# Long LSTM stage: bias matmuls per bank, even filler count per step, and a tail that builds its sums with scaled identities on TensorE

### What does this kernel compute?

```python
def _L2_ffn_ref(x, W_ih, W_hh, b_ih, b_hh, W_lin, b_lin, fw_att, bw_att):
    def _lstm(x, W_ih, W_hh, b_ih, b_hh):
        x_proj = jnp.einsum('btd,gd->btg', x, W_ih) + b_ih + b_hh
        ...
        def step(carry, xp):
            h, c = carry
            gates = xp + h @ W_hh.T
            i, f, g, o = jnp.split(gates, 4, axis=-1)
            c = jax.nn.sigmoid(f) * c + jax.nn.sigmoid(i) * jnp.tanh(g)
            h = jax.nn.sigmoid(o) * jnp.tanh(c)
            return ((h, c), h)
        _, hs = jax.lax.scan(step, (h0, c0), jnp.swapaxes(x_proj, 0, 1))
        return jnp.swapaxes(hs, 0, 1)
    lstm_out = _lstm(x, W_ih, W_hh, b_ih, b_hh)
    logits = jnp.einsum('bth,lh->btl', lstm_out, W_lin) + b_lin
    g = jax.lax.stop_gradient(jnp.argmax(logits, axis=-1).astype(lstm_out.dtype))[..., None]
    w = g * lstm_out
    inc = jnp.cumsum(w, axis=1)
    prefix = inc - w
    suffix = inc[:, -1:, :] - inc
    return 2.0 * lstm_out + prefix * fw_att + suffix * bw_att
```

### What does the change do?

The recurrence: the bias goes in as one matmul of 512 columns per bank (gate), and the 16 pieces of `W_ihT` and the fillers are dealt out over 32 steps so that every step has 640 columns besides its gates: in each group of eight steps one has the bias and one filler, four have a piece and four fillers, three have five fillers. The chunk before the loop is filled by 4 bias matmuls and 16 pieces, without the 16 fillers that followed. The tail: the two logits become one (difference of the weights); mask and product are one operation; the sums are made by one `tensor_scalar`, and 2h - fw*w + sums is added up in PSUM by matmuls with scaled identities, which also turn it. VectorE works one sequence ahead.

```diff
 with Stage(nc) as inner:
     sb2 = lambda n, s: inner.enter_context(nc.sbuf_tensor("l_" + n, s, F32))
     sem = lambda n: inner.sem("l_" + n)
-    ones = sb2("ones", [1, PIECE * B])
+    ones = sb2("ones", [1, N])
     b_sum = sb2("b_sum", [1, 4 * D])
     zeros = sb2("zeros", [P, P])
     sig_if, gc = sb2("sig_if", [P, 2, B]), sb2("gc", [P, 2, B])
...
-            def piece(t, n, par):
-                gate, k, kind = n // 8, n % 8 // 2, n % 2
-                o = G[:, par, gate, k * P:(k + 1) * P]
+            def bias(gate, par):
+                pe.matmul(G[:, par, gate, :], b_sum[0:1, gate * D:(gate + 1) * D], ones[0:1, :],
+                          start=True, stop=False, skip_group_check=True)
+            def piece(t, gate, k, par):
                 cols = slice(gate * D, (gate + 1) * D)
-                if kind == 0:
-                    pe.matmul(o, b_sum[0:1, cols], ones[0:1, :], start=(k == 0), stop=False,
-                              skip_group_check=True)
-                else:
-                    pe.matmul(o, res["W_ihT"][:, cols], seq[:, bass.ds(t + k * PIECE + 1, PIECE), :],
-                              start=False, stop=False, skip_group_check=True)
-            def fill(n, s, par):
-                for _ in range(n):
-                    pe.matmul(G[:, par, s // 8, s % 8 // 2 * P:(s % 8 // 2 + 1) * P],
+                pe.matmul(G[:, par, gate, k * P:(k + 1) * P], res["W_ihT"][:, cols],
+                          seq[:, bass.ds(t + k * PIECE + 1, PIECE), :],
+                          start=False, stop=False, skip_group_check=True)
+            def fill(n, gate, par):
+                for i in range(n):
+                    pe.matmul(G[:, par, gate, i % 4 * P:(i % 4 + 1) * P],
                               zeros[:, :], res["W_ihT"][:, 0:P], start=False, stop=False,
                               skip_group_check=True)
...
                                     start=False, stop=True, skip_group_check=True)
                     if ready is not None:
                         ins.then_inc(ready, 1)
-                if more:
-                    piece(t - s + CHUNK, s, 1 - par)
-                fill(FILLERS, s, 1 - par)
+                gate, k = s // 8, s % 8 - 1
+                if more and k < 0:
+                    bias(gate, 1 - par)
+                    fill(1, gate, 1 - par)
+                elif more and k < CHUNK // PIECE:
+                    piece(t - s + CHUNK, gate, k, 1 - par)
+                    fill(FILLERS - 1, gate, 1 - par)
+                else:
+                    fill(FILLERS, gate, 1 - par)
             pe.wait_ge(started, 4)
-            for n in range(32):
-                piece(0, n, 0)
-            fill(16, 31, 0)
+            for gate in range(4):
+                bias(gate, 0)
+            for k in range(CHUNK // PIECE):
+                for gate in range(4):
+                    piece(0, gate, k, 0)
             chunks(pe, step)
         @block.scalar
...
 with Stage(nc) as inner:
     sb2 = lambda n, s: inner.enter_context(nc.sbuf_tensor("l_" + n, s, F32))
     c2 = lambda n, **k: Count(inner, nc, "l_" + n, **k)
-    wrep, ones = sb2("wrep", [P, 2, P]), sb2("ones_n", [P, N])
-    hc, h2 = res["front_zF"], [z[:, :, :].rearrange("p t d -> p (t d)") for z in res["front_z"]]
-    l0 = [sb2(f"l0{i}", [P, N]) for i in range(2)]
-    g, w, inc, pre = (sb2(n, [P, N]) for n in ("g", "w", "inc", "pre"))
-    suf = g
-    oF = [sb2(f"oF{i}", [P, N]) for i in range(2)]
-    rep = c2("rep", per=1)
-    hc_ready, logits_ready, l0_ready = c2("hc_ready"), c2("logits_ready"), c2("l0_ready")
-    ch = Chain(inner, nc, "l_sums", 5)
-    oF_ready, oF_turned, x_done = c2("oF_ready", credit=1), c2("oF_turned"), c2("x_done", credit=1)
-    LG = [[bank(0), bank(1)], [bank(2), bank(3)]]
-    OT = [bank(4), bank(5)]
+    wdif, ones = sb2("wdif", [P, P]), sb2("ones_n", [P, N])
+    wd, bd, fb = sb2("wd", [P, 1]), sb2("bd", [P, 1]), sb2("fb", [P, 1])
+    two_i, neg_fw = sb2("two_i", [P, P]), sb2("neg_fw", [P, P])
+    hc = [sb2(f"hc{i}", [P, N]) for i in range(2)]
+    w = [sb2(f"w{i}", [P, N]) for i in range(2)]
+    inc = [sb2(f"inc{i}", [P, N]) for i in range(2)]
+    sums = [sb2(f"sums{i}", [P, N]) for i in range(2)]
+    rest = [sb2(f"rest{i}", [P, 1]) for i in range(2)]
+    rep, setup = c2("rep"), inner.sem("l_tail_setup")
+    hc_ready, logits_ready = c2("hc_ready"), c2("logits_ready")
+    w_ready, inc_ready, rest_ready = c2("w_ready"), c2("inc_ready"), c2("rest_ready")
+    sums_ready = c2("sums_ready")
+    turned, x_done = c2("turned", credit=2), c2("x_done", credit=2)
+    LG, OT = [bank(0), bank(1)], [bank(4), bank(5)]
     with nc.Block() as block:
         @block.tensor
         def _(pe):
             def logits(b, q):
                 pe.wait_ge(hc_ready.sem, hc_ready.done(b))
-                for k in range(2):
-                    ins = pe.matmul(LG[q][k], wrep[:, k, :], hc[q][:, :], start=True, stop=True)
-                ins.then_inc(logits_ready.sem, 1)
+                pe.matmul(LG[q], wdif[:, :], hc[q][:, :], start=True, stop=True)\
+                    .then_inc(logits_ready.sem, 1)
             def main(b, q, nxt):
                 if nxt:
                     logits(*nxt)
-                pe.wait_ge(oF_ready.sem, oF_ready.done(b))
+                def term(src, matrix, first=False, last=False):
+                    for t in range(T):
+                        cols = slice(t * P, (t + 1) * P)
+                        ins = pe.matmul(OT[q][:, cols], src[q][:, cols], matrix[:, :],
+                                        start=(first and t == 0), stop=last, skip_group_check=True)
+                    return ins
                 pe.wait_ge(x_done.sem, x_done.freed(b))
-                for t in range(T):
-                    ins = pe.transpose(OT[q][:, t * P:(t + 1) * P], oF[q][:, t * P:(t + 1) * P],
-                                       res["ident"][:, :])
-                ins.then_inc(oF_turned.sem, 1)
-            pe.wait_ge(rep.sem, 2)
+                term(hc, two_i, first=True)
+                pe.wait_ge(w_ready.sem, w_ready.done(b))
+                term(w, neg_fw)
+                pe.wait_ge(sums_ready.sem, sums_ready.done(b))
+                term(sums, res["ident"], last=True).then_inc(turned.sem, 1)
+            pe.wait_ge(rep.sem, 1)
             run_front_and_main(pe, logits, main)
         @block.gpsimd
...
         @block.scalar
         def _(a):
             def copy(b, q):
+                a.wait_ge(turned.sem, turned.freed(b))
                 a.activation(hc[q][:, :], seq[:, 1:N + 1, b], ACT.Copy).then_inc(hc_ready.sem, 1)
-                a.activation(h2[q][:, :], seq[:, 1:N + 1, b], ACT.Copy, scale=2.0)
-                a.wait_ge(logits_ready.sem, logits_ready.done(b))
-                a.activation(l0[q][:, :], LG[q][0], ACT.Identity, bias=res["b_lin"][:, 0:1])\
-                    .then_inc(l0_ready.sem, 1)
             def main(b, q, nxt):
                 if nxt:
-                    a.wait_ge(oF_ready.sem, oF_ready.freed(b))
                     copy(*nxt)
             run_front_and_main(a, copy, main)
         @block.vector
         def _(v):
-            v.memset(ones[:, :], 1.0).then_inc(rep.sem, 1)
-            v.tensor_copy(wrep[:, :, :], res["W_linT"][:, :].unsqueeze(2).broadcast_to([P, 2, P]))\
-                .then_inc(rep.sem, 1)
-            v.wait_ge(rep.sem, 2)
+            v.memset(ones[:, :], 1.0)
+            v.tensor_tensor(wd[:, :], res["W_linT"][:, 1:2], res["W_linT"][:, 0:1], ALU.subtract)\
+                .then_inc(setup, 1)
+            v.tensor_tensor(bd[:, :], res["b_lin"][:, 0:1], res["b_lin"][:, 1:2], ALU.subtract)
+            v.tensor_tensor(fb[:, :], res["fw_att"][:, :], res["bw_att"][:, :], ALU.subtract)
+            v.tensor_scalar(two_i[:, :], res["ident"][:, :], 2.0, None, ALU.mult)
+            v.tensor_scalar(neg_fw[:, :], res["ident"][:, :], res["fw_att"][:, 0:1], -1.0,
+                            ALU.mult, ALU.mult)
+            v.wait_ge(setup, 1)
+            v.tensor_copy(wdif[:, :], wd[:, :].broadcast_to([P, P])).then_inc(rep.sem, 1)
+            v.wait_ge(rep.sem, 1)
+            def sums_of(b, q):
+                v.wait_ge(logits_ready.sem, logits_ready.done(b))
+                v.scalar_tensor_tensor(out=w[q][:, :], in0=LG[q], scalar=bd[:, 0:1], in1=hc[q][:, :],
+                                       op0=ALU.is_gt, op1=ALU.mult).then_inc(w_ready.sem, 1)
+                v.wait_ge(w_ready.sem, w_ready.done(b))
+                v.tensor_tensor_scan(inc[q][:, :], ones[:, :], w[q][:, :], 0.0, ALU.mult, ALU.add)\
+                    .then_inc(inc_ready.sem, 1)
+                v.wait_ge(inc_ready.sem, inc_ready.done(b))
+                v.tensor_tensor(rest[q][:, :], inc[q][:, N - 1:N], res["bw_att"][:, :], ALU.mult)\
+                    .then_inc(rest_ready.sem, 1)
+                v.wait_ge(rest_ready.sem, rest_ready.done(b))
```

(27 more changed lines are left out.)

### Where does the old version spend its time?

One profiled execution on the slowest core, in us unless ns is written; L12 is line 12 of the kernel. 1 busy time (PEld: TensorE's weight loads), 2 busy tenths in 40 slices (PEclk: granted clock), 3 DMA queues, 4 the chain that ended last, 5 costly groups with the idle time before them and its releaser, 6 DMA issues. The chain is left out here.

```text
span 5651.4 us, 91736 instructions
## 1 busy us (share of the span) xinstructions
PE 5326.9 (94%) x31154; PEld 4249.8 (75%) x31154; DVE 2521.0 (45%) x9324; ACT 2032.5 (36%) x5306; POOL 281.8 (5%) x396
## 2 busy tenths in 40 slices
PE   8899987889999799999999879998999998999999
PEld 5688855667777699999999747776555556888888
DVE  3455477775555322222222464443333434555555
ACT  1244344443333223333223345554333433333332
POOL 1000001100000100000000000000111110000000
PEclk9999999999999799999899889998665868999999
DMA  4000000000000000000000000000000000000000
GB/s 129 1 0 0 1 0 1 0 0 0 0 0 0 1 2 2 2 2 2 2 2 2 1 1 0 0 0 1 1 0 0 0 0 1 6 4 6 4 6 6
DMA packets 31686, 25.42 MB, mean 4 GB/s; under 512 B 4250, under 2 KB 28882, under 8 KB 30932
## 3 DMA queue, kind: packets, MB, share of 16 engines
q1 hardware_dynamic: 30052, 20.94, 1.2%
q10 hardware_dynamic: 1392, 1.38, 0.1%
HBM read 18.12 MB, written 4.19 MB: 4 GB/s over the span
## 5 line engine op out<-in xcount | busy, mean ns | idle before, releaser
L704 PEld LDWEIGHTS psum<-r_L_W,m_hF 128*128 128x128 f32 (+1 forms) x6144 | 760.6, 191 | 110.0 <-issue 45.9
L704 PE MATMUL psum<-r_L_W,m_hF 128*128 128x128 f32 (+1 forms) x6144 | 772.4, 275 | 12.3 <-ACT m_hF L765 12.3
L1501 PE MATMUL psum<-r_W_ihT,l_zeros 128*128 128x128 f32 x5152 | 714.5, 288 | 0.0
L1501 PEld LDWEIGHTS psum<-r_W_ihT,l_zeros 128*128 128x128 f32 x5152 | 642.5, 199 | 30.0 <-issue 2.0
L1508 PE MATMUL psum<-l_seq,r_W_hhT 128*128 (+1 forms) x4096 | 520.9, 260 | 10.7 <-issue 10.7
L1508 PEld LDWEIGHTS psum<-l_seq,r_W_hhT 128*128 128x128 f32 x4096 | 516.1, 198 | 12.1 <-issue 11.8
L1550 DVE TENSOR_TENSOR l_prods<-l_sig_if,l_gc 128x32 f32<-128x32 f32 x512 | 98.8, 193 | 817.3 <-ACT l_gc L1531 817.3
L862 DVE SCALAR_TENSOR_TENSOR m_acc<-psum,m_c,m_acc 128x128 f32<-128x128 f32 x1344 | 378.5, 345 | 175.5 <-PE psum L704 169.1
L193 PE MATMUL psum<-m_z_high,m_W_high 128*128 128x512 f32 (+1 forms) x1024 | 436.3, 426 | 15.2 <-DVE m_W_low L831 15.1
L760 ACT ACTIVATE m_gate<-psum 128x512 f32<-128x512 f32 (+1 forms) x384 | 228.8, 596 | 597.6 <-PE psum L193 596.0
L809 DVE TENSOR_TENSOR m_hF<-psum,m_gate 128x512 f32<-128x512 f32 (+1 forms) x384 | 263.0, 689 | 389.0 <-ACT m_gate L760 385.2
(11 more groups left out here) (260 smaller groups left out, 8175.5 us busy)
## 6 DMA issues: line engine op xcount, KB each, us to landing
r_X<-in_x SPq DMA_DIRECT2D x16, 256.0 KB, 4.3
out_x<-r_X SPq DMA_DIRECT2D x16, 256.0 KB, 2.2
r_L_W<-in_L_w1T SPq DMA_DIRECT2D x1, 1364.0 KB
r_L_W<-in_L_w3T SPq DMA_DIRECT2D x1, 1364.0 KB
r_adj_t<-in_adj_t ACTq DMA_DIRECT2D x1, 1024.0 KB, 6.0
r_L_W<-in_L_w2T SPq DMA_DIRECT2D x8, 128.0 KB
r_WihT<-in_WihT SPq DMA_DIRECT2D x1, 1024.0 KB
r_WhhT<-in_WhhT SPq DMA_DIRECT2D x1, 1024.0 KB
```

The lines of the kernel that those rows point to most:

```text
L704: ins = pe.matmul(Y[e % 2][:, t * P:(t + 1) * P], hF[e % 2 * C + j][0:size, t * P:(t + 1) * P], w["W2"][0:size, e, j, :], start=(j == 0), ...
L1501: pe.matmul(G[:, par, s // 8, s % 8 // 2 * P:(s % 8 // 2 + 1) * P], zeros[:, :], res["W_ihT"][:, 0:P], start=False, stop=False, skip_group ...
```

### How fast was the old version?

| what | value |
|---|---|
| three timed runs | 5647.69, 5652.14, 5683.85 us |
| profiled execution | span 5651.4 us; its own time is not listed apart from that |
| granted clock of the whole span (mean) | 0.922 of full |
| busy share: TensorE matmul, VectorE, ScalarE | 94%, 45%, 36% |
| the 512 steps of the recurrence | from 1920.4 to 3197.4 us |
| of them the last 32 (no pieces) | from 3130.0 to 3197.4 us |
| tail, 16 sequences | from 3197.4 to 3316.7 us (end of the last addition to `X`) |

### What happened to the run time?

The kernel now needs 12.7% more time.

The changed kernel takes 6369.89 us (median of 4 runs, 6346.92 to 6383.73) against 5649.91 us before (4 runs, 5617.9 to 5683.85): a ratio of 1.1266, 95% interval 1.1216 to 1.1316, so about 720 us slower. The profiled execution took 6372.6 us, its span is 6370.3 us.

A forecast was written before the change was run, and what follows sets the result against it. It took TensorE's queue to bound the recurrence's steps, except in the last chunk, where queue and ScalarE/VectorE chain end together. Sum: 5652 - 139 (recurrence) - 3 (ahead of the loop) - 18 (tail) = 5492 us, range 5435 to 5570.

The forecast's parts named there:

- 139 us saved in the recurrence: Recurrence: mean step falls from 2.52 to about 2.23 us, 480 x 0.29 = 139 us saved.
- 3 ahead of it: Ahead of the recurrence loop: some 3 us saved.
- 18 in the tail: Tail: 16 x 6.2 = 99 us plus a few, against 119 us before, some 18 us saved.
- which brings seven in eight to the load of the last chunk: Recurrence: 128 columns less in each of 480 steps gives seven in eight the last chunk's load, 2.11 us.
- The rival that came true: Recurrence: TensorE too idle, clock falls to 0.74, step 2.85 us, 158 us more, 5810 us; chance of slower 0.03.
- clock dips: Recurrence: with loop ends, they put the old mean step 0.14 us above the undisturbed value; 0.10 to 0.12 kept.
- the new step at 2.12 us: Recurrence: undisturbed step after the change, from the last chunk's 2.11 us, with bias steps given 0.1 us more.
- ahead of the last chunk h waits for TensorE: Recurrence: in steps other than the last chunk's, h waits for TensorE; a step with a piece takes about 2.38 us.
- Its ring of copy, logits and 12 matmuls: Tail: copy, logits and 12 matmuls between turned(b-1) and turned(b), 5.1 us at full clock, 8.7 at low.
- a mixed clock: Tail: between full and low clock, about 6.2 us per sequence against 7.3 before.

### Why was the prediction wrong?

The forecast was 5492 us, 158 us less than before, as the sum of 139 us saved in the recurrence, 3 ahead of it and 18 in the tail; measured were 6370 us, 720 more than before.

**The main cause.** The change leaves 640 columns of bias, projection and filler matmuls (fillers multiply zeros and only keep TensorE busy) beside the gates in 480 of the 512 steps of the recurrence, where there were 768: one matmul of 128 columns less. With what is left TensorE's clock, once it has fallen to 1.2 GHz, does not rise again, and it fell 22 us into the loop: 1966 of the recurrence's 1988 us ran at a granted clock of 0.50, against 102 of 1277 before. A step without bias then takes 3.84 us instead of 2.27. In the profiled executions the recurrence took 711.5 us more for it; attention, which the change does not touch, added 52.9, and the tail gave 34.9 back. Two runs show the cause from both sides: the old kernel with four fillers instead of five, and nothing else changed, took 6423.3 us with the clock at 0.50; the changed kernel with one filler more per step took 5738.67 us, with the clock at 0.86 in the mean of the recurrence. What of the filler counts, its columns, its weight load or the time that it takes, no run separates.

**The step that failed** is the one from the load of the last chunk to its rate, "which brings seven in eight to the load of the last chunk". The forecast took the last chunk, 32 steps with four gates and five fillers, which ran at a full clock and 2.11 us a step, as the rate that the other 480 steps would have. But that chunk was entered at the full clock, behind the heavier steps. The same chunk, with the same instructions, took 3.84 us a step at 0.50 in the changed kernel, where the clock came in low. A stretch that holds a clock is no proof that it can raise one. With one filler more in the steps of every other chunk alone, and a bias of 128 rows, the light chunks kept the full clock too, and the kernel took 5527.05 us.

**The rival that came true was named and mis-sized.** The forecast gave the fall of the clock 3 chances in 100 of a slower kernel, and 5810 us. It took for the loop 0.74, the mean of a tail whose clock goes up and down between 0.50 and 1.00; the loop went to 0.50 and stayed. And it thought of idle time as what would cost the clock. By its matmul records, whose ends are modelled, TensorE was hardly idle: in the changed kernel it was busy in 21.77 of the 21.90 us ahead of the fall, and in the old kernel with four fillers in 29.02 of the 29.10 us ahead of it and in 400.00 of 400.00 us looked at behind it. The Trainium skill says on the page "TensorE: Matmul & The Clock Gate", section "Part 1: The HAM clock gate", that the low clock is the default and activity releases it; the traces here agree only in part, since in the changed kernel TensorE's matmul records filled 99% of the 1966 us at the low clock.

**What made it fall.** In the changed kernel the fall at 1929 us came some 3 us after the start of a bias matmul with a single row and 512 columns. With the bias spread over 128 rows (zeros below the first), same columns, the first trip of 64 steps had a full clock throughout; the fall came with two stops of about 3 us at the loop's end, and the clock then stayed low (6220.28 us). With one filler more and the single row the clock fell 43 times and rose each time; with one filler more and 128 rows, 6 times, at loop ends alone (5540.46 us). So in the changed kernel the single row decides how often the clock falls, the missing matmul whether it returns. Why a matmul with a single row lets it fall is not shown, nor what made it fall in the old kernel with four fillers, whose single-row matmuls have 128 columns. In the kernel before the clock fell 7 times in the recurrence and always recovered, which the forecast had booked as "clock dips" of a fixed price.

**The gain was mis-sized as well.** The forecast put the new step at 2.12 us and the saving at 139 us. At the full clock the step measured 2.27 us, with five fillers and with six: inside the loop the chain through ScalarE and VectorE ends it. The last chunk, from which 2.11 us came, lies behind the loop; there VectorE's last operation of a step starts 0.28 us after the end of the one before it, in the loop 0.39, and TensorE follows h by 0.05 instead of 0.13 us. That this comes from addresses that depend on the loop counter is argued, not shown. The old loop already showed the 2.27 us. The forecast said that ahead of the last chunk h waits for TensorE; in the loop that holds only for every second step, the one with a single-row bias piece, as these lines of the kernel before show:

```profile
2601.46 0.97 PEld L1508 LDWEIGHTS psum<-l_seq,r_W_hhT 128*128 128x128 f32 x8
...
2602.46 0.29 PEld L1491 LDWEIGHTS psum<-l_ones,l_b_sum 1*128 1x128 f32 x2
...
2603.42 0.18 DVE L1556 TENSOR_TENSOR l_seq<-l_sig_o,l_tanh_c 128x16 f32 x1 [0.39 <-ACT l_tanh_c L1535]
2603.98 0.97 PEld L1508 LDWEIGHTS psum<-l_seq,r_W_hhT 128*128 128x128 f32 x8
...
2604.87 0.30 PEld L1494 LDWEIGHTS psum<-l_seq,r_W_ihT 128*128 128x128 f32 x2
...
2605.95 0.18 DVE L1556 TENSOR_TENSOR l_seq<-l_sig_o,l_tanh_c 128x16 f32 x1 [0.39 <-ACT l_tanh_c L1535]
2606.26 0.97 PEld L1508 LDWEIGHTS psum<-l_seq,r_W_hhT 128*128 128x128 f32 x8
```

The bias step takes 2.52 us (2601.46 to 2603.98) and has h ready 0.38 us before the next gate weights load; the step with a piece of `W_ihT` has the same five fillers and takes 2.28 us, and there the weights follow h by 0.13 us. So about 0.25 us could be gained in 240 steps, an estimate of some 60 us from these rows, and not by a filler less. With the clock kept and the same 768 columns a step as before (one filler more than the change has, a bias of 128 rows) the recurrence took 1211.4 us, 65.5 less than before: half of the 139. Ahead of the loop the forecast had booked 3 us; the first gate matmul came 13.1 us earlier.

**The tail** was forecast at 18 us saved and gave 34.9 in the trace (147.8 to 112.9 us, with the first work of the next stage in both). Its ring of copy, logits and 12 matmuls took 5.06 us per sequence at a clock of 1.00, the forecast's full-clock value of 5.1, where a mixed clock had been assumed; the copies of two sequences that follow each other show it:

```profile
3910.72 1.08 ACT L1619 ACTIVATE l_hc<-l_seq 128x512 f32 x1 [3.98 <-PE psum L1599]
...
3915.78 1.07 ACT L1619 ACTIVATE l_hc<-l_seq 128x512 f32 x1 [3.98 <-PE psum L1599]
```

The new tail with the old recurrence measured no gain in the total (ratio 1.0023, interval 0.9982 to 1.0065), and that difference stays open.

### What carries over to other kernels?

A filler matmul that seems to delay the critical chain may be what brings TensorE's clock back, and it may delay nothing: here the steps took 2.27 us with it and without it. Before work is taken out of a latency-bound loop, look for the stretches of the old trace in which the clock rose, and ask whether the loop still does then what it did there, not whether a lighter stretch ran fast. Read the granted clock of a stretch together with the clock with which it was entered. Where light steps are wanted, keep heavier ones at regular places behind each stop: here, with a bias of 128 rows, every other chunk of 32 steps was enough.

### What did the runs show of the hardware that was not expected?

TensorE stayed at 0.50 of its clock for 1966 us without a break, while its matmul records filled 97 to 100% of every stretch looked at. A matmul with one row and 512 columns went ahead of 37 falls of the clock, where the same 512 columns with 128 rows went ahead of none (43 falls in the recurrence against 6 with the same fillers; the six in either kernel are at the ends of loop trips). And taking out a matmul whose result is zero, one of five in 480 steps of the old kernel, made the program 14% slower (6423.3 us, one run, against 5642.02).
